# Relation table of a graph network: the node's own row goes to the table by repeating transfers instead of by VectorE

### What does this kernel compute?

```python
def _L3_gnn_ref(nfeat, efeat, src, dst, etype, relation_weight, res_w1, res_w2):
    h = nfeat                                                  # 6250 x 64
    h_proj = jnp.einsum('nd,rde->rne', h, relation_weight)     # 32 relations
    t_r = h_proj[etype, src]
    h_r = h_proj[etype, dst]
    att = jnp.sum(t_r * jnp.tanh(h_r + efeat), axis=-1)
    ...                                                        # softmax of att over the edges of one dst: a
    msg = h[src] * a[:, None]
    h_nb = jax.ops.segment_sum(msg, dst, num_segments=N)
    ...
```

### What was edited?

The two slots of `rows_out` now hold only the projections (32 x 64 numbers for a partition). VectorE no longer writes the second halves. For each block SyncE starts two transfers: one of the projections to the first halves of the 32 rows, and one to the second halves whose source is the node's row in `chip.x`, read 32 times over by a source pattern with a step of zero. Both now have pieces of 64 numbers, 256 bytes, that lie 512 bytes apart in the table. The slots wait only for the first kind; the end of the stage waits for both.

```diff
-        wide_rows = ctx.enter_context(nc.sbuf_tensor("r_rows", [P, 2, rel, 2 * D], F32))
+        rows_out = ctx.enter_context(nc.sbuf_tensor("r_rows", [P, 2, rel, D], F32))
...
                     for b in range(blocks):
                         sp.wait_ge(rows_ready, BPC * c + b + 1)
-                        sp.wait_ge(x_side, BPC * c + b + 1)
-                        sp.dma_start(rows[b], wide_rows[:, b % 2, :, :]).then_inc(stored[b % 2], 16)
+                        sp.dma_start(rows[b][:, :, 0:D], rows_out[:, b % 2, :, :]).then_inc(stored[b % 2], 16)
+                        own = chip.x[:, bass.ds(BPC * c + b, 1), :].rearrange("p o d -> p (o d)")
+                        sp.dma_start(rows[b][:, :, D:2 * D], broadcast(own, 1, rel)).then_inc(x_stored, 16)
...
                     sp.wait_ge(stored[s], 16 * (stores[s] + 1))
+                sp.wait_ge(x_stored, 16 * plan.read_blocks)
...
-                def x_half(c, b, source):
-                    dve.wait_ge(stored[b % 2], 16 * (BPC // 2 * c + b // 2 + 1))
-                    nc.vector.tensor_scalar(wide_rows[:, b % 2, :, D:2 * D], broadcast(source, 1, rel), 1.0, None, ALU.mult)\
-                        .then_inc(x_side, 1)
-
...
-                    x_half(c, 0, x_chunks[:, at, 0, :])
-                    x_half(c, 1, x_chunks[:, at, 1, :])
                     column(later_x[:, at, :, :])
-                    x_half(c, 2, x_chunks[:, at, 2, :])
                     turn(c + 1, 1 - s)
-                    x_half(c, 3, x_chunks[:, at, 3, :])
...
-                for b in range(last_blocks):
-                    x_half(last, b, x_chunks[:, last, b, :])
-
...
-                        nc.scalar.copy(wide_rows[:, b % 2, q * per:(q + 1) * per, 0:D],
+                        nc.scalar.copy(rows_out[:, b % 2, q * per:(q + 1) * per, :],
```

More of the change, by code:

```diff
@@ L2194, in relation_stage @@
         cleared, loaded, y_ready, back, xt_ready = (sem(n) for n in ("cleared", "loaded", "y", "back", "xt"))
-        product, taken, rows_ready, x_side = sem("product"), sem("taken"), sem("rows"), sem("x_side")
+        product, taken, rows_ready, x_stored = sem("product"), sem("taken"), sem("rows"), sem("x_stored")
         stored = [sem(f"stored{s}") for s in range(2)]
```

### What did one profiled run look like?

The page is one execution under the profiler, slowest core; times in us unless marked ns, Lnnn a source line. Parts: engine busy times, 40 slices in busy tenths (PEclk is TensorE's granted clock), DMA queues, the critical chain, the costliest instruction groups (busy, mean ns, idle before and its releaser), DMA issues. The chain is left out here.

```text
span 5496.4 us, 151636 instructions
## 1 busy us (share of the span) xinstructions
PE 3845.8 (70%) x53685; PEld 3299.8 (60%) x53685; DVE 4203.1 (76%) x6934; ACT 2038.2 (37%) x3336; POOL 1596.4 (29%) x1667
## 2 busy tenths in 40 slices
PE   2736888879957875888885894666666666666664
PEld 1625777658846774888885233555555555555554
DVE  5768999836678886999997435777777777777775
ACT  0004666522210012666664343333333333333331
POOL 0001000000000000000000005777777777777770
PEclk9999999969979996999998895555555555555556
DMA  0012333216625642777774895555555555555551
GB/s 22 0 32 97 131 131 131 120 70 219 224 108 182 220 181 93 217 213 214 213 214 115 321 399 164 140 145 142 142 144 140 145 141 143 144 141 144 142 144 19
DMA packets 739853, 830.95 MB, mean 151 GB/s; under 512 B 602019, under 2 KB 609936, under 8 KB 714205
## 3 DMA queue, kind: packets, MB, share of 16 engines
q1 hardware_dynamic: 685793, 719.39, 41.7%
q0 software_dynamic: 53984, 110.54, 8.1%
HBM read 636.82 MB, written 192.88 MB: 151 GB/s over the span
## 5 line engine op out<-in xcount | busy, mean ns | idle before, releaser
L2600 POOL DMA_INDIRECT a_srow<-relations,a_idx x1616 | 1548.7, 958 | 493.6 <-issue 492.0
L2745 PE MATMUL psum<-a_planes,a_hot 128*128 128x64 bf16 x12120 | 756.3, 241 | 56.4 <-DVEq L2626 50.7
L2745 PEld LDWEIGHTS psum<-a_planes,a_hot 128*128 128x128 bf16 x12120 | 686.4, 129 | 108.0 <-issue 79.8
L882 PE MATMUL psum<-lin_planes,lin_counts 128*128 128x192 bf16 x7650 | 668.3, 248 | 11.1 <-ACT lin_counts L819 5.6
L882 PEld LDWEIGHTS psum<-lin_planes,lin_counts 128*128 128x128 bf16 x7650 | 638.2, 99 | 23.6 <-issue 14.0
L2777 PE MATMUL psum<-a_weight,a_srow 128*65 128x40 f32 x3232 | 394.0, 308 | 297.3 <-ACT a_weight L2721 297.3
L720 DVE TENSOR_TENSOR lin_room<-lin_hot_iota,lin_cur 125x1024 bf16<-125x1024 bf16 (+1 forms) x742 | 581.7, 853 | 22.7 <-issue 15.4
L2777 PEld LDWEIGHTS psum<-a_weight,a_srow 128*65 128x65 f32 x3232 | 370.5, 229 | 323.5 <-issue 323.5
L2712 ACT CAST a_planes<-psum 128x768 bf16<-128x768 f32 x202 | 161.4, 799 | 1016.6 <-DVEq L2621 1016.6
L1977 PE MATMUL psum<-e_now,e_lines 128*128 128x64 bf16 x8100 | 476.8, 193 | 60.5 <-DVE e_lines L1859 58.6
L819 ACT CAST lin_counts<-psum 128x500 bf16<-128x500 f32 (+1 forms) x689 | 410.3, 710 | 285.0 <-PE psum L864 281.4
(11 more groups left out here) (421 smaller groups left out, 7028.2 us busy)
## 6 DMA issues: line engine op xcount, KB each, us to landing
e_lines<-edge_keys SPq DMA_DIRECT2D x200, 832.0 KB, 5.1
lin_counts<-count_store SPq DMA_DIRECT2D x100, 1600.0 KB, 6.2
relations<-r_rows SPq DMA_DIRECT2D x49, 2048.0 KB, 6.3
count_store<-lin_counts SPq DMA_DIRECT2D x50, 1600.0 KB, 5.2
a_win<-relations SPq DMA_DIRECT2D x808, 96.0 KB
a_keys<-pair_keys SPq DMA_DIRECT2D x202, 256.0 KB, 4.1
a_ef<-in_edge_attr_dram SPq DMA_DIRECT2D x201, 256.0 KB
a_srow<-relations,a_idx POOLq DMA_INDIRECT x1616
```

What stands on the lines that cost most here:

```text
L882: last = self.nc.tensor.matmul(lin.sum_ps[s], lin.counts[:, s, h, :], lin.planes[:, h, :], start=(h == 0), stop=(h == plan.nb - 1))
L2600: pool.indirect_dma_start(out=srow[:, b, j, 0:2 * D], out_offset=None, in_=table, in_offset=bass.IndirectOffsetOnAxis(ap=idx[:, b, j:j + 1 ...
L2745: last = nc.tensor.matmul(head_ps[b][:, j * D:(j + 1) * D], hot[:, b, c, j * P:(j + 1) * P], planes[:, b, k, q, c, :], start=(c == 0 and k ...
```

### How long did it take before?

| what | value |
| --- | --- |
| time, median of 3 runs | 5503.4 us (5499.63 to 5506.32) |
| the profiled execution's own time | 5498.19 us |
| its span | 5496.4 us |
| busy: PE / DVE / ACT / POOL | 70% / 76% / 37% / 29% of the span |
| transfers of `relations<-r_rows` | 49 of 2048.0 KB, 6.3 us from issue to landing |
| DMA over the span | 151 GB/s mean |

### Faster or slower?

| | before | after |
| --- | --- | --- |
| time, median | 5502.75 us (4 runs) | 5729.07 us (4 runs, 5727.43 to 5732.31) |
| span of the profiled execution | 5496.4 us | 5728.3 us |
| first store of the table issued | 3056.0 us | 3059.5 us |
| first instruction of the next stage | 3316.4 us | 3538.65 us |
| between the two | 260.3 us | 479.2 us |

What follows compares the result with a forecast made beforehand. The prediction took the relation stage to turn from TensorE-bound to DMA-bound by 256-byte pieces, losing about 215 us: 5503 + 215 = 5718 us. It predicted 5720 us, between 5665 and 5830, with chance 0.96 for slower.

Steps and rivals of the forecast that it cites:

- What sets the pace before: Relation stage before the change: TensorE sets the pace at 5.26 us a block, with the DMA having hardly anything to spare.
- VectorE's 49 copies of 1.23 us: Relation stage: VectorE, busy a third of the time, copies beside the path; removing the copies gives back nothing.
- The rate of the new stores: Table stores in 256-byte pieces: about 217 GB/s, as in the stage's loads and final store; 9.7 us a block.
- The forecast of 474 us for the whole stage: Relation stage after the change: the table needs 474 us at 217 GB/s against 259 before, losing about 215 us.
- What could have made it dearer: New table stores: 32-fold source reads or one queue issuing over 4,000 pieces could cost more; 180 GB/s would give 5815 us.
- The way to the other side: Table stores: alternating halves landing close together run near 400 GB/s; time stays near 5503 us; chance of no change 0.03.
- What the sum left out: Whole kernel: the sum 5503 + 215 = 5718 us counts only the relation stage; later stages start later, their work unchanged.
- as full: Final store before the change: at 0.95 of the engines and 218 GB/s, as full as the table's stores at 400.

### Why was the prediction right?

The prediction was 5720 us with a range of 5665 to 5830; 5729 us was measured. The main cause of the slowdown is the size of the pieces in which the table is stored: 49 blocks of 2,048 KB went out in pieces of 16 KB at about 400 GB/s, and now go in 8,192 pieces of 256 bytes a block at 216 GB/s. With that part alone put into the old kernel (each block's transfer cut into two transfers of 256-byte pieces, VectorE's copies kept, no row read repeatedly), the kernel took 5730.7 us beside 5497.7 of the old one, and the stage 478.1 us; with the whole change it took 5729 us and 479.2.

**What sets the pace before.** The prediction said that TensorE does, at 5.26 us a block, with the DMA nearly full, and that VectorE's 49 copies of 1.23 us lie beside the path. The part on VectorE is shown: with the copies left out and the single large transfer kept, the kernel took 5502.0 us beside 5497.7 (ratio 0.999 to 1.0033), and the stage 260.3 us as before. That TensorE sets the pace rests on the trace alone, where it is busy 50.00 of 50 us in two windows of the stage; no run made its work shorter, so how much faster pieces of 16 KB could go than 400 GB/s is open. A share of 76% for VectorE over the span says nothing here; in this stage it was busy 18 us of 50 and waited for slots.

**The rate of the new stores.** It was taken from places of the old trace that move 256-byte pieces, the final store (218 GB/s) and the stage's own loads (216). The new stage ran at 215 to 216 GB/s, 9.64 us a block where 9.7 was forecast, and grew by 218.9 us where 215 was forecast. The forecast of 474 us for the whole stage was 5 short of 479.2: 49 blocks at 9.64 us make 472, and the rest is the start and the last landing. The final store was the firmer of the two sources, at 217 to 218 GB/s in the windows between 5488 and 5494 us; three windows of 2 us over the loads read 204, 218 and 216. So a rate read from a transfer of 9 us held for a stage of 479 us. The Trainium skill, in "DMA: Bandwidth & Descriptors", section "Specifications", puts the smallest transfer for the full rate at 512 bytes. The trace agrees for 256-byte pieces (216 against 400 GB/s). Pieces of 512 bytes did not reach the full rate in the one kernel that had them: when each block's one transfer read pieces of 512 bytes, begun 576 bytes apart, into a dense destination, it moved 311 GB/s and the kernel took 5570.8 us. Whether 512-byte pieces without such gaps would reach it was not measured.

**What could have made it dearer.** The prediction named a source row read 32 times and issues of over 4,000 pieces by one queue. Neither showed a cost. Without repeated reading the kernel took 5730.7 us, and the stage 478.1 beside 479.2. With the node's own rows issued from ScalarE's queue beside SyncE's it was 5728.5 us, at 216 GB/s again, although SyncE's issues had filled 9.2 of 9.7 us of each step. Those long issues are a result: the first one, into an empty queue, took 0.66 us for 4,096 pieces, the later ones 4.6. With half of each block's bytes in 4,096 pieces of 256 bytes and the other half in 128 pieces of 8 KB, the issue of the 4,096 took 0.38 us and the issue of the 128 behind it 6.72, so an issue is long for what is ahead of it in the queue. The Trainium skill, same page, section "Rules for kernel authors", says that spreading transfers over issuing engines brings no bandwidth, since they share the same 16 DMA engines; the unchanged 216 GB/s agrees.

**The way to the other side.** It was that pieces of alternating halves, landing close together, would run near 400 GB/s. They do not, and their places do not matter: with the same 256-byte reads written densely, one behind the other, the rate was 216 GB/s and the stage 477.8 us.

**What the sum left out.** The measured difference is 226 us, the stage's part 219. The rest, some 7 us, is not explained by a run. Four kernels whose table stores are all of 256-byte pieces took 2176.8 to 2207.1 us behind the stage, beside 2180.0 before the change, so the rest is within what that part varies by and is not put down to the change.

**Loose in the argument.** The prediction called the final store "as full" as the table's stores because the DMA share read 0.95 for both. The conclusion held, but the share is no measure of how full the engines are with bytes: with pieces of 512 bytes it read 1.06 at 311 GB/s, with 256 bytes 0.96 at 216, with 16 KB 0.94 to 0.95 at 400. The rate at that piece size carried the forecast, not the share.

### What carries over to other kernels?

Before work is moved from an engine to a transfer, write down the size of each contiguous piece on both sides and look in the same trace for a transfer with pieces of that size: its GB/s prices the new one. An interleaved table whose halves come from different places is best put together in SBUF first and stored in whole rows, as long as the engine that does so waits anyway; here 49 copies beside the path saved some 220 us of DMA. An issue that becomes long is to be compared with the first issue into an empty queue before the issuing engine is blamed.

### What was not expected of the hardware?

- Pieces of 512 bytes, begun 576 bytes apart in the source, were not free of the penalty. With all 16 DMA engines at work, a piece of 256 bytes took 18.8 ns of one engine (9.64 us x 16 / 8,192) and one of 512 bytes 26.3 ns (6.73 us x 16 / 4,096). At the old 400 GB/s, or 25 bytes a ns for one engine, their bytes alone would be 10.2 and 20.5 ns; so 8.6 and 5.8 ns are extra. These are estimates, and low ones if large pieces could go faster than the 400 GB/s at which TensorE's pace held them. The two extras differ, so "a fixed price for each piece" is only a first approximation: it gave 7.3 us a block for the 512-byte pieces, and 6.73 was measured. Why they differ is open, since those pieces also began at other places.
- Pieces of 256 bytes on one side are enough: with source pieces of 256 bytes written densely the rate was 216 GB/s, and a block took 9.64 us where the projections were read densely and written in pieces, beside 9.62 where they were in pieces on both sides. Pieces of 512 bytes were tried on the source side alone.
- TensorE's granted clock, 1.00 (2.4 GHz) in the stage before, fell at times to the lower level, 1.2 GHz, in the kernel after; windows of 50 us read 0.83 to 0.86. Four matmuls of 512 columns took 1.04 us in one step and 1.89 in the next:

```profile
3300.54 1.04 PE L2314 MATMUL psum<-r_w_planes,r_xt 128*128 128x512 bf16 x4 [2.37 <-ACT r_rows L2285]
...
3310.24 1.89 PE L2314 MATMUL psum<-r_w_planes,r_xt 128*128 128x512 bf16 x4 [4.48 <-ACT r_rows L2285]
```

  Before the second of them TensorE had been idle for 4.48 us; the clock read 1.00 from 3306 to 3308 us, 0.50 from 3310 to 3316 with TensorE at work again, and 0.99 from 3316 to 3318. The idle time just before does not decide it alone: at 3349.14, after 2.94 us of idle time, four matmuls took 1.04 us, and the next four, with no such pause between, took 1.89. The lower clock cost nothing here, as ScalarE's waits in the stage show (releaser, us in total, times):

```profile
  DMA relations<-r_rows: 354.0, 47
  PE psum L2316: 58.5, 10
```

  All ten waits for TensorE lie before 3069 us, at the start of the stage (the first of them, 50.8 us, before its first block was ready). From 3076 us on, ScalarE found PSUM full each time a slot came free, and waited only for stores to land.
